# Attention scores from transposed fp32 projections on four 32-row tiles, in place of stacked fp16 parts

**Profiler page.** One profiled execution on the slowest core, in us unless ns is written; L12 is line 12 of the kernel. 1 busy time (PEld: TensorE's weight loads), 2 busy tenths in 40 slices (PEclk: granted clock), 3 DMA queues, 4 the chain that ended last, 5 costly groups with the idle time before them and its releaser, 6 DMA issues.

```text
span 96.4 us, 2788 instructions; the slowest of 8 cores (95.5 to 96.4 us)
## 1 busy us (share of the span) xinstructions
PE 85.0 (88%) x1121; PEld 63.6 (66%) x1121; DVE 77.4 (80%) x268; ACT 68.3 (71%) x131; POOL 37.7 (39%) x75
## 2 busy tenths in 40 slices
PE   4959889998899998987999999996999999999340
PEld 1327659975688555746786796765478899889220
DVE  4398999989999768688998489869968699887970
ACT  6965398338579999897896999988952854466310
POOL 4530766002320274785455730695956002000220
PEclk9999999999999999999999999999999999999975
DMA  2898000000000000000000000000000000000023
GB/s 63 121 295 240 10 3 7 0 0 0 0 10 0 3 0 7 0 0 7 0 0 0 7 0 0 10 0 0 0 7 0 0 7 0 0 0 0 16 97 112
DMA packets 1965, 2.46 MB, mean 26 GB/s; under 512 B 224, under 2 KB 1600, under 8 KB 1952
## 3 DMA queue, kind: packets, MB, share of 16 engines
q1 hardware_dynamic: 1952, 2.28, 8.9%
HBM read 1.76 MB, written 0.52 MB: 24 GB/s over the span
## 4 chain that ended last, share of the span: by engine, by line
PE 48%; DVE 31%; ACT 8%; POOL 4%; DMA 4%; issue 2%; SPq 0%
PE ps L539 22%; PE ps L309 16%; ACT G L508 5%; DVE ff_hl L259 4%; PE ps L573 4%; DMA x_sb<-x 4%; DVE ff_xn_sb L95 3%; DVE att_xn_sb L95 2%; DVE ff_zs_sb L252 2%; PE ps L313 2%; PE ps L543 2%; DVE ff_zg L248 2%; DVE ff_zs_sb L249 2%; POOL att_rs L114 1%; PE ps L332 1%
## 5 line engine op out<-in xcount | busy, mean ns | idle before, releaser
L526 POOL TENSOR_SCALAR_AFFINE_SELECT G<-G 128x512 f32<-128x512 f32 x32 | 20.3, 640 | 17.8 <-ACT G L508 16.6
L508 ACT ACTIVATE G<-ps 128x768 f32<-128x768 f32 x32 | 24.4, 815 | 2.1 <-PE ps L539 2.0
L539 PE MATMUL ps<-G,vf 128*32 128x256 f32 (+1 forms) x256 | 13.1, 331 | 0.0
L259 DVE SCALAR_TENSOR_TENSOR ff_hl<-ps,ff_hh 128x512 f16<-128x512 f32 x16 | 10.7, 684 | 0.9 <-ACT ff_hh L285 0.8
L285 ACT ACTIVATE ff_hh<-ps 128x512 f16<-128x512 f32 x16 | 9.0, 592 | 2.9 <-PE ps L309 2.9
L309 PE MATMUL ps<-w2h,ff_hh 128*128 128x155 f16 x64 | 10.2, 231 | 0.0
L309 PE MATMUL ps<-w2l,ff_hh 128*128 128x155 f16 x64 | 10.2, 231 | 0.0
L539 PEld LDWEIGHTS ps<-G,vf 128*32 128x32 f32 x256 | 6.9, 109 | 4.5 <-POOL G L526 1.0
L539 PE MATMUL ps<-q_stack,k_stack 64*128 64x128 f16 (+1 forms) x128 | 8.8, 246 | 0.3 <-DVE qk L444 0.3
L573 PE MATMUL ps<-ident,qk 128*128 128x128 f16 x128 | 8.6, 219 | 0.0
L1403 PE MATMUL ps<-warm 128*128 128x512 f16 (+1 forms) x25 | 7.3, 393 | 1.2 <-DVE warm L872 1.2
(11 more groups left out here) (126 smaller groups left out, 218.6 us busy)
## 6 DMA issues: line engine op xcount, KB each, us to landing
x_sb<-x SPq DMA_DIRECT2D x4, 128.0 KB, 4.1
out_x<-x_sb SPq DMA_DIRECT2D x4, 128.0 KB, 1.9
aw_in<-attention SPq DMA_DIRECT2D x1, 384.0 KB, 5.5
second_in<-second SPq DMA_DIRECT2D x1, 310.0 KB, 4.5
stack_in<-stack SPq DMA_DIRECT2D x1, 192.0 KB, 4.2
first_in<-first SPq DMA_DIRECT2D x1, 141.5 KB, 3.7
first_in<-first SPq DMA_DIRECT2D x1, 128.0 KB, 4.0
stack_in<-stack SPq DMA_DIRECT2D x1, 48.0 KB, 5.1
```

Of the source, the lines that this page charges most:

```text
L259: e.scalar_tensor_tensor(out=self.hl[:, s, cs, :], in0=self.hidden_bank(s, k), scalar=0.0, in1=self.hh[:, s, cs, :], op0=ALU.max, op1=ALU. ...
L508: e.activation(m.G[:, k, :, 0:SW], self.score_banks(b, k), ACT.Square, bias=1.0, scale=0.25 / (WS * WS)).then_inc(self.squares, 1)
L526: e.affine_select(out=g, in_=g, compare_op=ALU.is_ge, fill=0.0, base=0, pattern=[[0, SP], [1, P]], channel_multiplier=-1).then_inc(self.ma ...
L539: return e.matmul(out, lhsT, rhs, start=start, stop=stop, skip_group_check=True, **kw)
```

**Old kernel.**

| what | before |
|---|---|
| time, median of 3 runs (lowest to highest) | 98.46 us (98.32 to 98.92) |
| span of the profiled execution, slowest core | 96.4 us |
| spans of the eight cores | 95.5 to 96.4 us |
| PE busy | 85.0 us (88%), 1121 matmuls |
| DVE busy | 77.4 us (80%) |
| ACT busy | 68.3 us (71%) |
| POOL busy | 37.7 us (39%) |
| chain that ended last | PE 48%, DVE 31%, ACT 8%, POOL 4%, DMA 4% |

**Computes.**

```python
def taylor_exp(x):   # x: (b, h, l, 16)
    x2 = (x[..., :, None] * x[..., None, :]).reshape(...) / (rd * r2)
    return concatenate([ones, x / rrd, x2], axis=-1)

def attention(x, Wq, Wk, Wv, Wo):            # 16 heads, FD = 16, HD = 8
    q, k, v = x @ Wq, x @ Wk, x @ Wv         # split by head
    qf, kf = taylor_exp(q), taylor_exp(k)
    A = tril(einsum('bhnd,bhmd->bhnm', qf, kf))
    y = einsum('bhnm,bhme->bhne', A, v)
    z = 1.0 / (einsum('bhld,bhld->bhl', qf, cumsum(kf, axis=2)) + EPS)
    return (y * z[..., None]) @ Wo

def mole(x, W, b, A, Bm, Rw):                # 3 experts of rank 8
    gates = softmax(x @ Rw)
    return x @ W + b + (1 / 8) * sum_e(gates[e] * (x @ A[e]) @ Bm[e])

x = x + 0.5 * ffn(layernorm(x))              # ffn: mole, relu, mole
x = x + attention(layernorm(x))
x = x + 0.5 * ffn(layernorm(x))
```

**Patch.** q and k are projected the other way round: the weights are stationary and the normalised x streams, so that features stand on the partitions. Each comes out of PSUM in fp32 in one piece of 128x512; of k two copies are made, each multiplied by a 0/1 column that keeps the even or the odd heads, so that a row tile of 32 partitions holds two heads and one of them counts. The scores are then fp32 matmuls on four row tiles of 32, four heads at once into four PSUM banks, still squared in pairs. The splitting of q and k into parts, their transposes and the stack copies are gone. The attention's buffers are one per sequence, G has two copies, some buffers of the two feed-forwards are shared, and the PSUM tables and the order on every engine are new. The layer norm on DVE uses another instruction, and its shift moves from GpSimd to DVE.

The diff, cut. Left out are the semaphores' new names, the same index edits elsewhere, and most of the new orders, of which the part up to the first scores is shown.

```diff
+            e.scalar_tensor_tensor(out=self.nmr[:, s, :], in0=self.mv[:, s, :, 0], scalar=-1.0, in1=self.rs[:, s, :],
+                                   op0=ALU.mult, op1=ALU.mult).then_inc(self.shift, 1)
...
         def norm(s):
             for t in range(ST):
-                last = e.tensor_scalar(self.xn_sb[:, s, t, :], self.x_tile(s, t), self.mv[:, s, t, 0:1],
-                                       self.rs[:, s, t:t + 1], ALU.subtract, ALU.mult)
+                last = e.scalar_tensor_tensor(out=self.xn_sb[:, s, t, :], in0=self.x_tile(s, t), scalar=self.mv[:, s, t, 0:1],
+                                              in1=self.rs[:, s, t:t + 1].broadcast_to([P, D]), op0=ALU.subtract, op1=ALU.mult)
...
-        def rstd_and_shift(s):
-            self.power.after(e.tensor_tensor(self.rs[:, s, :], self.ve[:, s, :], self.m.neg_half[:, :], ALU.pow))
-            self.power.wait(e)
-            for t in range(ST):
-                last = e.tensor_scalar(self.nmr[:, s, t:t + 1], self.mv[:, s, t, 0:1], -1.0, self.rs[:, s, t:t + 1],
-                                       ALU.mult, ALU.mult)
-            last.then_inc(self.rstd, 1)
...
-    def qk_bank(self, b, which):
-        return self.bank("qk", b, which).rearrange("p (t h c) -> p t h c", t=ST, c=FD)
-
-    def stack_bank(self, b, which, half):
-        return self.bank("stack", b, which, half).bitcast(F16).rearrange("p (u n) -> p u n", n=LEN)
-
     def v_bank(self, b):
         return self.bank("v", b)[:, 0:LEN].rearrange("p (t h c) -> p t h c", h=NH, c=HD)
 
-    def score_banks(self, b, k):
-        first = self.banks["scores"][b][k]
+    def score_bank(self, b, j, i):
+        return self.m.ps[:, self.banks["scores"][b][2 * j + i // 2] + i % 2, 0:SW]
+
+    def score_pair(self, b, p):
+        first = self.banks["scores"][b][p]
         return self.m.ps[:, first:first + 2, 0:SW]
...
-        def qk_lo(b, which):
-            e.tensor_tensor(m.qk[:, :, which, :, 1 + which, :], self.qk_bank(b, which), m.qk[:, :, which, :, 0, :],
-                            ALU.subtract).then_inc(self.qk_lo, 1)
-
-        def hi_again(b, which):
-            e.tensor_copy(m.qk[:, :, which, :, 2 - which, :], m.qk[:, :, which, :, 0, :]).then_inc(self.hi_again, 1)
-
-        def stack(b, which, half):
-            e.tensor_copy(m.stack[which][:, b % 2, 4 * half:4 * half + 4, :], self.stack_bank(b, which, half)).then_inc(self.stack_dve, 1)
+            e.tensor_tensor(m.axl[:, b, :], self.bank("xT", b)[:, 0:LEN], m.axh[:, b, :], ALU.subtract).then_inc(self.xT_lo, 1)
+
+        def q_out(b):
+            e.tensor_copy(m.q[:, b, :], self.bank("q", b)).then_inc(self.q_dve, 1)
+
+        def k_out(b, parity):
+            e.tensor_scalar(m.k[:, b, parity, :], self.bank("k", b), m.parity[:, parity:parity + 1], None, ALU.mult).then_inc(self.k_dve, 1)
...
-        def qk_hi(b, which):
-            e.activation(m.qk[:, :, which, :, 0, :], self.qk_bank(b, which), ACT.Copy).then_inc(self.qk_hi, 1)
-
-        def hi_again(b, which):
-            e.activation(m.qk[:, :, which, :, 2 - which, :], m.qk[:, :, which, :, 0, :], ACT.Copy).then_inc(self.hi_again_act, 1)
-
-        def stack(b, which, half):
-            e.activation(m.stack[which][:, b % 2, 4 * half:4 * half + 4, :], self.stack_bank(b, which, half),
-                         ACT.Copy).then_inc(self.stack_act, 1)
+            e.activation(m.axh[:, b, :], self.bank("xT", b)[:, 0:LEN], ACT.Copy).then_inc(self.xT_hi, 1)
+
+        def q_out(b):
+            e.activation(m.q[:, b, :], self.bank("q", b), ACT.Copy).then_inc(self.q_act, 1)
+
+        def k_out(b, parity):
+            e.activation(m.k[:, b, parity, :], self.bank("k", b), ACT.Identity, scale=m.parity[:, parity:parity + 1]).then_inc(self.k_act, 1)
...
-        def square(b, k):
-            e.activation(m.G[:, k, :, 0:SW], self.score_banks(b, k), ACT.Square, bias=1.0, scale=0.25 / (WS * WS)).then_inc(self.squares, 1)
+        def square(b, p):
+            e.activation(m.G[:, b % 2, p, :, 0:SW], self.score_pair(b, p), ACT.Square, bias=1.0,
+                         scale=0.25 / (WS * WS)).then_inc(self.squares, 1)
...
-        def project_hi(b, which):
-            cols = slice(which * NH * FD, (which + 1) * NH * FD)
-            for t in range(ST):
-                out, tok = self.bank("qk", b, which)[:, t * NH * FD:(t + 1) * NH * FD], slice(t * P, (t + 1) * P)
-                mm(out, m.axh[:, b % 2, tok], m.wqkh[:, cols], t == 0, False)
-                mm(out, m.axh[:, b % 2, tok], m.wqkl[:, cols], False, False)
-
-        def project_lo(b, which):
-            cols = slice(which * NH * FD, (which + 1) * NH * FD)
-            for t in range(ST):
-                out, tok = self.bank("qk", b, which)[:, t * NH * FD:(t + 1) * NH * FD], slice(t * P, (t + 1) * P)
-                last = mm(out, m.axl[:, b % 2, tok], m.wqkh[:, cols], False, True)
-            last.then_inc(self.qk_ps, 1)
-
-        def stack(b, which, half):
-            for n in range(4):
-                u = 4 * half + n
-                for t in range(ST):
-                    rows = m.qk[:, t, which, 2 * u:2 * u + 2, :, :].rearrange("p h k c -> p (h k c)")
-                    last = e.transpose(self.stack_bank(b, which, half)[:, n, t * P:(t + 1) * P], rows, m.ident16[:, :])
-            last.then_inc(self.stack_ps, 1)
-
-        def scores(b, k):
-            p = b % 2
-            for kt, (n0, c0) in enumerate(((0, 0), (P, LEN))):
-                for h in range(2):
-                    rows = slice(64 * h, 64 * h + 64)
-                    last = mm(self.score_banks(b, k)[:, h, c0:c0 + LEN - n0], m.stack[1][rows, p, k, kt * P:(kt + 1) * P],
-                              m.stack[0][rows, p, k, n0:LEN], kt == 0, kt == 1, tile_position=(64 * h, 0))
+        def projected_hi(b, what, first):
+            for c in range(2):
+                out, cols = self.bank(what, b)[:, c * LEN:(c + 1) * LEN], slice(first + c * P, first + (c + 1) * P)
+                mm(out, m.wqkh[:, cols], m.axh[:, b, :], c == 0, False)
+                mm(out, m.wqkl[:, cols], m.axh[:, b, :], False, False)
+
+        def projected_lo(b, what, first):
+            for c in range(2):
+                out, cols = self.bank(what, b)[:, c * LEN:(c + 1) * LEN], slice(first + c * P, first + (c + 1) * P)
+                last = mm(out, m.wqkh[:, cols], m.axl[:, b, :], False, True)
+            return last
+
+        def q_hi(b):
+            projected_hi(b, "q", 0)
+
+        def q_lo(b):
+            projected_lo(b, "q", 0).then_inc(self.q_ps, 1)
+
+        def k_hi(b):
+            projected_hi(b, "k", NH * FD)
+
+        def k_lo(b):
+            projected_lo(b, "k", NH * FD).then_inc(self.k_ps, 1)
+
+        def scores(b, j):
+            half, parity = j // 2, j % 2
+            for kt, n0, c0 in ((0, 0, 0), (1, P, LEN)):
+                for i in range(4):
+                    rows = slice(32 * i, 32 * i + 32)
+                    last = mm(self.score_bank(b, j, i)[:, c0:c0 + LEN - n0],
+                              m.k[rows, b, parity, half * LEN + kt * P:half * LEN + (kt + 1) * P],
+                              m.q[rows, b, half * LEN + n0:(half + 1) * LEN], kt == 0, kt == 1, tile_position=(32 * i, 0))
             last.then_inc(self.s_ps, 1)
...
-        m.axh, m.axl = sb("axh", [P, 2, LEN], F16), sb("axl", [P, 2, LEN], F16)
-        m.qk = sb("qk", [P, ST, 2, NH, 4, FD], F16)
-        m.stack = [sb(n, [P, 2, NH // 2, LEN], F16) for n in ("q_stack", "k_stack")]
+        m.xn_sb, m.y_sb = sb("xn_sb", [P, BATCH, ST, D], F32), sb("y_sb", [P, BATCH, ST * D], F32)
+        m.xh, m.xl = sb("xh", [P, BATCH, LEN], F16), sb("xl", [P, BATCH, LEN], F16)
+        m.hh, m.hl = sb("hh", [P, BATCH, HC, LEN], F16), sb("hl", [P, BATCH, HC, LEN], F16)
+        m.axh, m.axl = sb("axh", [P, BATCH, LEN], F16), sb("axl", [P, BATCH, LEN], F16)
+        m.q = sb("q", [P, BATCH, 2 * LEN], F32)
+        m.k = sb("k", [P, BATCH, 2, 2 * LEN], F32)
         m.vf = sb("vf", [P, 2, ST, NH // 2, 2, 3 * 16], F32)
         m.vh, m.vl = sb("vh", [P, 2, ST, NH, HD + 1], F16), sb("vl", [P, 2, ST, NH, HD + 1], F16)
-        m.G = sb("G", [P, NH // 2, 2, SP * P], F32)
-        m.YT = sb("YT", [P, 2, LEN], F32)
-        m.den = sb("den", [P, ST, NH], F32)
-        m.yn = sb("yn", [P, ST, NH, HD], F32)
-        m.yh, m.yl = sb("yh", [P, LEN], F16), sb("yl", [P, LEN], F16)
+        m.G = sb("G", [P, 2, NH // 2, 2, SP * P], F32)
+        m.YT = sb("YT", [P, BATCH, 2, LEN], F32)
+        m.den = sb("den", [P, BATCH, ST, NH], F32)
+        m.yn = sb("yn", [P, BATCH, ST, NH, HD], F32)
+        m.yh, m.yl = sb("yh", [P, BATCH, LEN], F16), sb("yl", [P, BATCH, LEN], F16)
...
-            "xT": [0, 1, 6, 2], "hidden": [[4, 2], [3, 1], [0, 5], [2, 1]],
-            "y": [6, 7, 6, 2], "gates": {0: 0}, "zsT1": [0, 5, 3, 4], "zsT2": [4, 3, 5, 0]})
+            "xT": [0, 1, 6, 2], "hidden": [[2, 1], [0, 4], [1, 6], [2, 3]],
```

(331 more changed lines are left out.)

955 lines of the change are left out of this document (331 added, 624 removed).

**Estimate beforehand.** TensorE was taken to bound the attention stage; 1.5 to 2.9 us less work, 1 to 2.5 us less idling and about half a microsecond from the first feed-forward made about 4 us together: 94.4 us, range 91.3 to 98.4.

**Outcome.** The edit saved 3.8% of the run time.

The kernel takes 94.6 us (94.33 to 95.13, 4 runs) against 98.39 us before in the same comparison: ratio 0.9623, 95% interval 0.9596 to 0.9650, so 3.8 us less. The forecast was 94.4 us.

A forecast was written before the change was run, and what follows sets the result against it.

The forecast's parts named there:

- TensorE sets the pace of the attention stage: Attention stage: TensorE is busy 37.97 of 40 us at full clock, while DVE and ACT leave about 7 us each.
- 1.5 to 2.9 us less TensorE work, from transposes and scores: Attention: transposes save 7.2 us and fp16 scores 6.9; 16 fp32 groups add 11.2 to 12.6; net 1.5 to 2.9 less.
- DVE and ACT are relieved by 6 to 8 us each, and TensorE idles 1 to 2.5 us less: Attention: fewer evictions and copies relieve each engine 6 to 8 us; shorter chains and new buffers cut TensorE idling 1 to 2.5.
- The forecast's own terms: DVE evictions: eight low parts and ten stack copies of 0.69 us each go; six fp32 evictions of low-part size come.
- Half a microsecond from the first feed-forward, nothing from the last: Feed-forwards: the first loses one DVE piece from its chain, about half a microsecond; the last one stays.
- the upper price: Attention scores: the top of the range priced for 16 fp32 groups, 0.79 us each and 12.6 us in all.
- The strongest way to slower: Attention scores: four row tiles run only two at a time, groups take about 1.4 us, kernel 104 us; slower: 0.10.

**Why the prediction was right, and which of its steps were not.**

**The main cause.** The kernel is 3.8 us faster mainly because the attention stage is 3.34 us shorter (50.76 to 47.42 us), half by less TensorE work (busy 48.64 to 47.00 us) and half by less waiting of TensorE (idle 2.12 to 0.42 us). Of the work, the new q and k path takes away 1.4 us (transposes of 7.8 us and fp16 scores of 7.5 us go, fp32 scores of 13.9 us come) and the head sums, which now stand in pairs, 0.8 us; other work in the stage grew by 0.6 us. The start gives another 1.46 us and the end 0.50. That makes 5.3 us on one core that kept its clock (96.4 to 91.1 us; it was the slowest before, so this is on the high side). About 1.2 us are not seen in the time, since other cores lost them to a low clock. Neither half worked by itself in the forms that were tried. With 10.8 us of passes put back on DVE and 7.1 on ACT, in the new order, the kernel took 104.4 us. With the new q and k path in the old order and the old buffers, and only three entries of the old bank table changed, it took 110.4 us. These two runs do not divide the gain: both are slower than the kernel before, and the new orders and buffers with the old path were not tried.

**"TensorE sets the pace of the attention stage."** Right upwards: with 128 transposes put back as TensorE work alone, 8.7 us of it, the stage grew by 7.85 us and the kernel by 8.5. Downwards only a little room is left: with q and k in fp16 TensorE was busy 8.4 us less in the stage, and the stage shrank by 3.55 us.

**"1.5 to 2.9 us less TensorE work, from transposes and scores."** The net came out at 1.4 us, just below the range, and the prices behind it missed by more. The 16 fp32 groups take 0.87 us each, 13.9 us and not 11.2 to 12.6. The transposes and the fp16 scores held TensorE for 15.3 us and not 14.1: their prices were read where they stood in a row, and alone they cost more (56 ns for a transpose in a run of 24, 67 ns in a group of eight). That the two misses nearly offset each other is luck. The price of the fp32 group was taken from head sums, of which three in a row took 0.70 us each and a lone one 0.79. Score groups mostly stand alone, and their stationary tile is 128 columns wide instead of 32. With only 32 of its columns loaded, the load fell from 184 to 104 ns and a group from 0.87 to 0.78 us, as much as a lone group of head sums (0.79). The Trainium skill, page "TensorE: Matmul & The Clock Gate", section "LDWEIGHTS (loading the stationary operand)", has the load go by columns and not by rows. By that rule a narrow k tile loads as fast as the narrow tile of the head sums, and the trace agrees (104 ns with 32 rows, 109 ns with 128); four times the columns took 1.8 times as long (184 against 104 ns).

**"DVE and ACT are relieved by 6 to 8 us each, and TensorE idles 1 to 2.5 us less."** The idle time of TensorE in the stage fell by 1.70 us, as forecast. The relief was larger on DVE: over the whole kernel it is busy 77.4 to 65.8 us on the slowest cores, 11.6 us less, and ACT 68.3 to 60.3 us, 8.0 us less. The forecast's own terms give 8.3 us for DVE (18 passes of 0.69 us less six), and not in them were, for DVE, the copies of v that moved to ACT (1.7 us on DVE before), the second copies of the high parts (1.3 us on DVE, 2.5 on ACT) and the new layer norm instruction. The prediction took the saved evictions and the new buffers to bring the shorter waiting, and had no term for the order and the banks. In the old order, with the old buffers, the saved evictions brought none: a group on four row tiles writes four PSUM banks at once, and TensorE and ScalarE then waited for each other, with TensorE idle 11.4 us of the stage. So an order, banks and buffers made for the new path are a condition of the gain; which of the three counts for most was not tried.

**"Half a microsecond from the first feed-forward, nothing from the last."** The start gave 1.46 us and the end 0.50 on the one core, more than forecast. Over the cores the attention stage began at 24.7 to 25.6 us before, and at 23.9 to 24.2 us on the five cores of after that kept their clock. Of the start 1.05 us are idle time of TensorE (4.11 to 3.06 us); which of the moved pieces gave it was not tried.

**What was not forecast.** In the kernel after, TensorE idles 1.4 to 2.3 us ahead of its first transposes; before the change it was 0.8 us on core 7. The three cores that idled 2.1 to 2.3 us then lost their clock (core 4 stood at 0.57 on the average from 8 to 12 us, mostly at 1.2 GHz), and these cores ended at 92.5 to 92.6 us where the others ended near 91.2. With eight more warm-up matmuls in that gap all eight cores ended at 91.0 to 91.7 us, and the kernel took 93.4 us instead of 94.6. The Trainium skill, page "TensorE: Matmul & The Clock Gate", section "What's actually happening", says that an idle TensorE falls back to 1.2 GHz and a busy one gets 2.4 GHz; both levels and that order stand in these rows. So the forecast of 94.4 us came out near 94.6 partly by luck, by terms that offset each other: scores 1.3 us dearer than the upper price against 1.2 us more of transposes and old scores taken out, and a clock loss of 1.2 us against a gain at the start and end that was about 1.5 us larger.

**The strongest way to slower.** Row tiles that overlap only two at a time would have made a group 1.4 us and the kernel 104 us. A group takes 0.87 us with its four tiles, so they do overlap. The danger that the runs showed was another: four banks taken at once, with which the old order took 110.4 us.

**What to carry to other kernels.**

Price a matmul group by rows that match it in two more things than columns and precision: the width of its stationary tile, and whether it stands alone or in a run; here a group took 0.87 us where 0.70 to 0.79 had been read. Price what is taken out with the same care: 15.3 us went where 14.1 had been counted. Before tiling by rows, count the PSUM banks that one group takes and who must empty them; the same path took 94.6 us with new banks, buffers and orders and 110.4 us in the old ones. And look at the spans and clocks of all cores after a change in the first microseconds: a gap of 2.1 to 2.3 us on three cores there went with a low clock and cost 1.2 us of the time, and eight matmuls on zeros gave it back.

**What the runs showed of the hardware.**

- A layer norm of a 128x128 fp32 tile took DVE 485 to 492 ns as tensor_scalar with two per-partition scalars, and 390 ns as scalar_tensor_tensor with one of them broadcast along the row. No run exchanged the instruction alone.
- A load of a 32-row, 128-column fp32 tile took 184 ns, of a 32-row, 32-column one 104 ns, and of a 128-row, 32-column one 109 ns.
- 128 small transposes cost 56 ns each in a run of 24 and 68 ns each in groups of eight between score groups (0.54 us for eight).
- The granted clock can fall in the middle of the attention too: with q and k in fp16 one core stood at 0.50 from 36 to 42 us while TensorE was busy 5.35 of 6 us, and ended at 91.6 us where the fastest ended at 87.3. What set it off was not found.
